# Row maxima of a causal attention: three of six part products, two tiles in the halves of the array

### Which function is being tuned?

```python
scores = jnp.einsum('bhqd,bhkd->bhqk', Q, K) / jnp.sqrt(jnp.float32(d_k))
causal = jnp.tril(jnp.ones((S, S), dtype=bool))
scores = jnp.where(causal, scores, -jnp.inf)
attn = jax.nn.softmax(scores, axis=-1)
out = jnp.einsum('bhqk,bhkd->bhqd', attn, V)
```

### What was edited?

The maxima are taken from three of the six part products (first by first, second by first, first by second part), on 48 rows. Two tiles, one on rows 0 to 47 and one on rows 64 to 111 from a second copy of the operands, are issued one behind the other into different banks. The first pass has four banks instead of three, the accumulator one instead of two; so the value sums of the two groups of query blocks share it, and each strip that is finished early is copied out on its own (five copies a head instead of two). Tiles are due in pairs, twice a round, over 92% of the rounds instead of 88%. The second pass keeps all six products.

```diff
@@
-    work = [sum(job[2] for job in jobs[:j + 1]) for j in range(len(jobs))]
-    job_end = [sum(w <= work[-1] * min(1.0, (g + 1) / R / 0.88) for w in work) for g in range(R)]
-    FS, NS, NE = 3, 3, 8
-    COPIES = (max(i for i, tiles in enumerate(rounds) if any(t[1] < 4 for t in tiles)), R - 1)
+    work = [sum(job[2] for job in jobs[:2 * j + 2]) for j in range(PAIRED)]
+    pair_end = [sum(w <= work[-1] * min(1.0, (g + 1) / (2 * R) / 0.92) for w in work) for g in range(2 * R)]
+    FS, NS, NE = 4, 3, 8
+    FIRST_END = [4 * p + 3 for p in range(4)]
+    READS = 5
...
+        q_upper = sb("q_upper", [P, 3, S], BF16)
+        k_upper = sb("k_upper", [P, 3, S], BF16)
...
-        acc_ps = ps("acc_ps", [P, 2, BANK])
+        acc_ps = ps("acc_ps", [P, BANK])
@@ tensor
-            def first_job(h, j):
-                qt, k0, width, diagonal, _ = jobs[j]
-                pe.wait_ge(first_read, h.past(J, max(0, j - FS + 1)))
-                done = pe.matmul(first_ps[:, j % FS, 0:width], q_rows[0:ROWS, h.slot, qt * P:(qt + 1) * P],
-                                 k_rows[0:ROWS, h.slot, k0:k0 + width], start=True, stop=diagonal is None)
-                if diagonal is not None:
-                    done = pe.matmul(first_ps[:, j % FS, diagonal:diagonal + P], ident_bf[:, :], mask_first[:, :],
-                                     start=False, stop=True)
-                done.then_inc(first_ready, 1)
+            def first_pair(h, i):
+                pe.wait_ge(first_read, h.past(J, max(0, 2 * i + 1 - FS + 1)))
+                for upper in range(2):
+                    j = 2 * i + upper
+                    qt, k0, width, diagonal, _ = jobs[j]
+                    q, k, row = ((q_rows, k_rows, 0), (q_upper, k_upper, 64))[upper]
+                    done = pe.matmul(first_ps[:, j % FS, 0:width], q[row:row + 3 * HD, h.slot, qt * P:(qt + 1) * P],
+                                     k[row:row + 3 * HD, h.slot, k0:k0 + width], start=True, stop=diagonal is None)
+                    if diagonal is None:
+                        done.then_inc(first_ready, 1)
+                for j in (2 * i, 2 * i + 1):
+                    diagonal = jobs[j][3]
+                    if diagonal is not None:
+                        pe.matmul(first_ps[:, j % FS, diagonal:diagonal + P], ident_bf[:, :], mask_first[:, :],
+                                  start=False, stop=True).then_inc(first_ready, 1)
@@ times_v
+                if g == 0:
+                    pe.wait_ge(acc_read, h.at(READS, 1))
+                elif g - 1 in FIRST_END:
+                    pe.wait_ge(acc_read, h.at(READS, 2 + FIRST_END.index(g - 1)))
@@ step
-                    for i in range(4):
-                        j = job_if_due(n, j, j < job_end[g])
-                        if i == 2:
-                            times_v(h, g)
-                            j = job_if_due(n, j, j < job_end[g])
-                        if g + 1 < R or not last:
-                            scores(m, t0 + i)
-                    while j < job_end[g]:
-                        j = job_if_due(n, j, True)
+                    for half in range(2):
+                        if g + 1 < R or not last:
+                            scores(m, t0 + 2 * half)
+                            scores(m, t0 + 2 * half + 1)
+                        if i < PAIRED:
+                            i = pairs_due(n, i, pair_end[2 * g + half])
+                        if half == 0:
+                            times_v(h, g)
@@ scalar
+                    if t % 4 == 2:
+                        copies()
...
+                if g in FIRST_END:
+                    p = FIRST_END.index(g)
+                    act.wait_ge(out_stored[0], h.past(4 * DMA, 0))
+                    act.wait_ge(pv_done, h.at(T, NE + 4 * g + p + 1))
+                    nc.scalar.copy(out_t[32 * p:32 * p + VW, 0, :], acc_ps[32 * p:32 * p + VW, :]).then_inc(acc_read, 1)
+                elif g == R - 1:
...
+                    nc.scalar.copy(out_t[:, 1, :], acc_ps[:, :]).then_inc(acc_read, 1)
@@ vector
-                    dve.wait_ge(first_ready, h.at(J, j + 1))
+                    if j % 2 == 0:
+                        dve.wait_ge(first_ready, h.at(J, j + 2))
```

More of the change, by code:

```diff
@@ L132, in attention @@
     J = len(jobs) + 1
+    PAIRED = len(jobs) // 2
     R, T = len(rounds), 4 * len(rounds)
-    work = [sum(job[2] for job in jobs[:j + 1]) for j in range(len(jobs))]
-    job_end = [sum(w <= work[-1] * min(1.0, (g + 1) / R / 0.88) for w in work) for g in range(R)]
-    FS, NS, NE = 3, 3, 8
-    COPIES = (max(i for i, tiles in enumerate(rounds) if any(t[1] < 4 for t in tiles)), R - 1)
-    LOADED = 7 * DMA
+    work = [sum(job[2] for job in jobs[:2 * j + 2]) for j in range(PAIRED)]
[3 more added lines that the diff above has]
+    READS = 5
+    LOADED = 13 * DMA
     with ExitStack() as ctx:
@@ L181, in load @@
                 q, k, n, full = q_rows[:, h.slot, :], k_rows[:, h.slot, :], h.index, loaded[h.slot]
[L182 to L185, removed]
+                qu, ku = q_upper[:, h.slot, :], k_upper[:, h.slot, :]
+                sp.dma_start(q[0:2 * HD], q_parts[n][0:2]).then_inc(full, DMA)
+                sp.dma_start(k[0:2 * HD], k_parts[n][0].partition_broadcast(2)).then_inc(full, DMA)
+                sp.dma_start(q[2 * HD:3 * HD], q_parts[n][0]).then_inc(full, DMA)
+                sp.dma_start(k[2 * HD:4 * HD], k_parts[n][1].partition_broadcast(2)).then_inc(full, DMA)
+                sp.dma_start(qu[64:64 + 2 * HD], q_parts[n][0:2]).then_inc(full, DMA)
+                sp.dma_start(ku[64:64 + 2 * HD], k_parts[n][0].partition_broadcast(2)).then_inc(full, DMA)
+                sp.dma_start(qu[64 + 2 * HD:64 + 3 * HD], q_parts[n][0]).then_inc(full, DMA)
+                sp.dma_start(ku[64 + 2 * HD:64 + 3 * HD], k_parts[n][1]).then_inc(full, DMA)
+                sp.dma_start(q[3 * HD:5 * HD], q_parts[n][1:3]).then_inc(full, DMA)
                 sp.dma_start(q[5 * HD:6 * HD], q_parts[n][0]).then_inc(full, DMA)
+                sp.dma_start(k[4 * HD:5 * HD], k_parts[n][0]).then_inc(full, DMA)
                 sp.dma_start(k[5 * HD:6 * HD], k_parts[n][2]).then_inc(full, DMA)
@@ L196, in store_out @@
             def store_out(h, s):
-                sp.wait_ge(acc_read, h.at(2, s + 3))
+                sp.wait_ge(acc_read, h.at(READS, 1 + (READS if s else READS - 1)))
                 for c in range(4):
@@ L210, in step @@
                 store_out(h, 1)
-            sp.sem_inc(acc_read, 2)
-            begin_at_one(sp, first_read, shift_stored, *out_stored)
+            begin_at_one(sp, acc_read, first_read, shift_stored, *out_stored)
             load(Head(0, 0))
@@ L264, in times_v @@
             def times_v(h, g):
+                if g == 0:
+                    pe.wait_ge(acc_read, h.at(READS, 1))
+                elif g - 1 in FIRST_END:
+                    pe.wait_ge(acc_read, h.at(READS, 2 + FIRST_END.index(g - 1)))
                 for p, (kt, c, start, _) in enumerate(rounds[g]):
-                    if kt == 0 and c in (0, S // BANK - 1):
-                        pe.wait_ge(acc_read, h.at(2, 1 + c // 4))
                     pe.wait_ge(exp_ready, h.at(T, NS + 4 * g + p + 1))
-                    pe.matmul(acc_ps[32 * p:32 * p + VW, c // 4, start:BANK], v_cols[:, h.slot, kt, :],
+                    pe.matmul(acc_ps[32 * p:32 * p + VW, start:BANK], v_cols[:, h.slot, kt, :],
                               exps[:, (4 * g + p) % NE, start:BANK], start=kt == 0, stop=kt == 4 * c + 3,
@@ L278, in start_second, with pairs_due @@
                     scores(h, t)
[L280 to L284, removed]
+            def pairs_due(h, i, due):
+                for n in range(i, due):
+                    first_pair(h, n)
+                return max(i, due)
             def step(h, last):
-                n, j = h.next(1), len(jobs) + 1 if last else 0
+                n, i = h.next(1), PAIRED + 1 if last else 0
                 if not last:
@@ L291, in step @@
                 for g in range(R):
-                    if j == len(jobs):
+                    if i == PAIRED:
                         turn_maxima(n)
-                        j += 1
+                        i += 1
                     if g + 1 == R and not last:
@@ L297, in step @@
                     m, t0 = (h, 4 * g + 4) if g + 1 < R else (n, 0)
-                    for i in range(4):
-                        j = job_if_due(n, j, j < job_end[g])
-                        if i == 2:
-                            times_v(h, g)
-                            j = job_if_due(n, j, j < job_end[g])
-                        if g + 1 < R or not last:
-                            scores(m, t0 + i)
-                    while j < job_end[g]:
-                        j = job_if_due(n, j, True)
+                    for half in range(2):
[5 more added lines that the diff above has]
+                        if half == 0:
+                            times_v(h, g)
             first = Head(0, 0)
```

(16 more changed lines are left out.)

### Where does the old version spend its time?

One profiled execution on the slowest core, in us unless ns is written; L12 is line 12 of the kernel. 1 busy time (PEld: TensorE's weight loads), 2 busy tenths in 40 slices (PEclk: granted clock), 3 DMA queues, 4 the chain that ended last, 5 costly groups with the idle time before them and its releaser, 6 DMA issues. The chain is left out here.

```text
span 6529.1 us, 101602 instructions
## 1 busy us (share of the span) xinstructions
PE 5865.2 (90%) x29700; PEld 2741.1 (42%) x29700; DVE 4215.3 (65%) x6934; ACT 2697.6 (41%) x5424; POOL 1252.0 (19%) x681
## 2 busy tenths in 40 slices
PE   7699999999997886999999999979897989678889
PEld 3223333333333552233333333336554555466655
DVE  5688787877862236887878878622345632798832
ACT  1046666666673221566666666732221111000011
POOL 1598700000000112000000000001131100577710
PEclk9789999999998997899999999989998999777799
DMA  6412200000002123000000000021101110000011
GB/s 182 123 57 79 67 19 30 17 30 21 27 4 89 55 83 122 23 23 29 18 30 17 30 24 24 4 82 50 48 10 54 39 47 29 27 20 19 20 37 32
DMA packets 216345, 283.99 MB, mean 43 GB/s; under 512 B 17186, under 2 KB 188196, under 8 KB 207140
## 3 DMA queue, kind: packets, MB, share of 16 engines
q1 hardware_dynamic: 198180, 246.14, 12.1%
q0 software_dynamic: 4064, 25.18, 1.1%
q10 hardware_dynamic: 13600, 6.56, 0.3%
HBM read 183.19 MB, written 94.11 MB: 42 GB/s over the span
## 5 line engine op out<-in xcount | busy, mean ns | idle before, releaser
L351 DVE TENSOR_REDUCE a_piece_max<-a_first_ps 128x1 f32<-128x512 f32 (+3 forms) x4608 | 2676.2, 640 | 643.5 <-PE a_first_ps L244 397.5
L323 ACT ACTIVATE a_exps<-a_second_ps 128x512 f32<-128x512 f32 (+3 forms) x4608 | 2243.0, 566 | 1306.1 <-PE a_second_ps L257 809.1
L241 PE MATMUL a_first_ps<-a_k_rows,a_q_rows 96*128 96x512 bf16 (+3 forms) x4608 | 1730.7, 379 | 129.9 <-DMA a_v_cols<-v_cols 98.3
L257 PE MATMUL a_second_ps<-a_q_rows,a_k_rows 98*128 98x512 bf16 (+3 forms) x4608 | 1557.6, 365 | 41.1 <-ACT a_exps L323 27.5
L270 PE MATMUL a_acc_ps<-a_exps,a_v_cols 128*32 128x512 f32 (+3 forms) x9216 | 1213.6, 572 | 0.0
L241 PEld LDWEIGHTS a_first_ps<-a_k_rows,a_q_rows 96*128 96x128 bf16 x4608 | 449.7, 98 | 1410.7 <-DVE a_piece_max L351 1060.4
L257 PEld LDWEIGHTS a_second_ps<-a_q_rows,a_k_rows 98*128 98x128 bf16 x4608 | 444.5, 98 | 589.0 <-ACT a_exps L323 332.0
L888 POOL MEMSET m_spread<- 16x256 f32 x2 | 0.6, 302 | 3038.0 <-POOLq L1960 3038.0
L1034 PE MATMUL f_up_ps<-f_xt,f_wi 128*128 128x512 f32 x896 | 406.7, 597 | 9.8 <-DMA f_bias_out<-in_L_ffn_down_bias_dram 9.8
L1045 PE MATMUL f_y_ps<-f_wd,f_act_t 128*128 128x256 f32 x1792 | 392.1, 379 | 0.0
L1045 PEld LDWEIGHTS f_y_ps<-f_wd,f_act_t 128*128 128x128 f32 x1792 | 338.3, 190 | 46.5 <-issue 1.9
(11 more groups left out here) (216 smaller groups left out, 5322.0 us busy)
## 6 DMA issues: line engine op xcount, KB each, us to landing
v_cols<-p_v_tiles SPq DMA_DIRECT2D x16, 1024.0 KB, 7.1
a_v_cols<-v_cols SPq DMA_DIRECT2D x32, 512.0 KB
f_raw<-x SPq DMA_DIRECT2D x32, 512.0 KB, 4.5
q_parts<-p_parts SPq DMA_DIRECT2D x32, 384.0 KB, 2.7
k_parts<-p_parts SPq DMA_DIRECT2D x32, 384.0 KB, 2.8
a_q_rows<-q_parts SPq DMA_DIRECT2D x32, 384.0 KB
a_k_rows<-k_parts SPq DMA_DIRECT2D x32, 384.0 KB
x<-f_y SPq DMA_DIRECT2D x24, 512.0 KB, 3.2
```

The lines of the kernel that those rows point to most:

```text
L241: done = pe.matmul(first_ps[:, j % FS, 0:width], q_rows[0:ROWS, h.slot, qt * P:(qt + 1) * P], k_rows[0:ROWS, h.slot, k0:k0 + width], start ...
L257: done = pe.matmul(second_ps[:, slot, start:BANK], k_rows[0:ROWS + 2, h.slot, kt * P:(kt + 1) * P], q_rows[0:ROWS + 2, h.slot, q0 + start: ...
L323: nc.scalar.activation(exps[:, t % NE, start:BANK], second_ps[:, t % NS, start:BANK], ACT.Exp, scale=HD ** -0.5).then_inc(exp_ready, 1)
L351: nc.vector.reduce_max(piece_max[:, qt, piece:piece + 1], first_ps[:, j % FS, 0:width], AX.X).then_inc(first_read, 1)
```

### How long did it take before?

| | |
|---|---|
| time, median of 3 runs (lowest to highest) | 6534.62 us (6534.36 to 6534.98) |
| the profiled execution: its span | 6529.1 us |
| TensorE matmul, busy | 5865.2 us (90%) |
| VectorE, busy | 4215.3 us (65%) |
| ScalarE, busy | 2697.6 us (41%) |
| first-pass matmuls (line 241) | 1730.7 us busy |
| second-pass score matmuls (line 257) | 1557.6 us busy |
| value products (line 270) | 1213.6 us busy |
| first-pass reductions on VectorE (line 351) | 2676.2 us busy |
| exponentials on ScalarE (line 323) | 2243.0 us busy |

### What was predicted before the run?

TensorE bounds the attention at 102.6 us a head; 13.4 - 9 - 2 = 2.4 us, plus 0.7 us of waits, gives 3.1 us x 30 mixed heads = 93 us less: 6440 us, 6270 to 6640.

### Faster or slower?

Run time went up by 3.4%.

| | before | after |
|---|---|---|
| time, median | 6534.49 us (6534.28 to 6534.98, 4 runs) | 6757.61 us (6753.76 to 6768.63, 4 runs) |
| ratio to before, 95% interval | | 1.0344 [1.0329, 1.0359] |
| the profiled execution: its span | 6529.1 us | 6752.0 us |
| mixed stretch of the first attention, from the first head's transposed maxima to the last head's | 1563.2 us | 1660.4 us |
| the same, second attention | 1560.2 us | 1653.3 us |

The account below looks back on a forecast made before the run.

Parts of the forecast that it names:

- 13.4 - 9 = 4.4 us a head: Interleaved attention heads: 13.4 us saved by overlapping row halves, less 9 us for added changes of the array's shape.
- The two row halves share the array and save about 13.4 us a head: First-pass pairs on TensorE: a pair costs the wider tile once, dropping about 61 full-tile times a head, 13.4 us.
- Each change of the array's shape costs about 0.09 us, 9 us a head: TensorE, into and out of the halves: a round's two changes become five; 33 rounds x 3 x 0.09 us.
- Three more copies delay value sums by about 2 us a head: Copies out of the one accumulator bank, 0.59 us each, can delay value sums: about 2 us.
- Waits for VectorE shrink by 0.7 us with the fourth bank: Mixed heads: some waits for VectorE, 0.24 us in the round shown, should go with the fourth bank: 0.7 us.
- The strongest way to the other side: Halves don't overlap, or each shape change drains the array 0.2 us: about 4 us a head longer, 6655 us; slower 0.34.
- the bound of 11 us a head: VectorE needs about 86 us a head for reductions, so at most some 11 of 102.6 us can be won.
- the 6260 us: Time that VectorE's floor gives, about 6260 us, if changes into the row halves cost nothing.

### Why was the prediction wrong?

The forecast was 6440 us, 93 us less than before; measured were 6757.61 us, 223 us more. The main cause is that TensorE now waits. The largest part stands at the end of each head's first pass, where TensorE waits for the row maxima to be stored and its clock falls: with that wait taken away (the two rows of the queries that hold the maxima left at zero) the kernel took 6641.49 us, 116 us less. The expected gain stayed small as well: the forecast had the halves at 13.4 - 9 = 4.4 us a head, 132 us in 30 heads; with both tiles of a pair in the full array, all else changed, the kernel took 6807.65 us, so they bring 50 us. That kernel has the columns and the changes of shape of the kernel before and is 273 us slower, so the loss lies in the other parts of the change.

- *The two row halves share the array and save about 13.4 us a head.* Right. Their matmuls start at the same time; the count of columns gives 12.9 us. With both tiles put one behind the other into the same half the kernel took 7176.27 us, 419 us more (14.0 us in each of 30 heads, of which up to 2.8 us are a lower clock in that run, by an estimate from the mean granted clocks).
- *Each change of the array's shape costs about 0.09 us, 9 us a head.* Right in kind and nearly in size. 0.32 us stand between starts where neighbours of one shape have 0.22. A head has 119 more changes, not 99, since pairs with a diagonal are followed by a mask in the full array; that is 11.3 us by the count. The two runs that differ in the shape alone (7176.27 against 6807.65 us) give 12.3 us at most, and 8.2 us if the lower clock of the first is taken off. So this is the main reason that the expected gain didn't come: the price of the shapes is nearly as large as what the overlap saves. The Trainium skill, page "TensorEngine Tiling (Array Packing)", section "Key Properties", says that a change of tiling mode drains TensorE; the trace agrees in that each change costs some 0.10 us, and doesn't show whether a drain is what takes them.
- *Three more copies delay value sums by about 2 us a head.* Right in the order of work before: one accumulator put into the kernel before cost 50 us, 1.7 us in each of 30 heads. In the changed kernel weight loads waited less for the copies (18.2 us in all, against 32.6 us in that run), so there it may cost less.
- *Waits for VectorE shrink by 0.7 us with the fourth bank.* This is the step that failed. The sum had only terms for TensorE's own work, took the waits as nearly fixed, and let them shrink. The 0.24 us that it went by stand in a row of weight loads; the matmuls of the kernel before did not wait for a bank at all in the mixed heads of the first attention, so there was nothing to win. After the change they wait 32.5 us there, 2.2 us a head, and with the waits at the end of the first pass 5.6 us a head where it was 0.2. The likely reason is the hand-over in twos: the four banks are two pairs, a pair needs two of them free at once, and VectorE waits for two full ones (it was idle 888.4 us before its reductions instead of 643.5). No run took this away alone.
- *Not in the sum at all: what hangs on the end of the first pass.* The forecast used the 92% of the rounds as VectorE's share of a head, and not for what comes behind. The last tiles are now due in round 34 of 36 instead of round 32, and the maxima go through TensorE, VectorE and a store before the next head's scores can start. Before, 6.6 us lay between the last maximum and these scores, and other work filled them; after, it is 4.2 us, TensorE stands 2.2 us of it waiting for the store, and 6.8 us of each head or more run at half the clock. This is the main measured loss, the 116 us above. Pulling the first pass forward again (pairs due over 88% of the rounds) removed the wait for the store and didn't help, 6783.78 us: TensorE waited for VectorE's banks, 4.3 instead of 2.2 us a head, and 1.84 instead of 0.91 us for the maxima, because the program puts their transposition straight behind the last pair there and other work behind it. An order that puts the transposition off was not run. The Trainium skill, page "TensorE: Matmul & The Clock Gate", section "Why this matters for your kernels", advises against idle gaps of TensorE between bursts, since the clock then falls; the trace agrees with the direction, though the gaps here are shorter than those that the page warns of: 0.5 behind a stretch busy 4.75 of 6.80 us, 1.00 behind one busy 6.24 of 6.70 us. In the run with 88% it fell for 3.4 us behind the wait of 1.84 us.
- *Also not in the sum: the operands' second copy.* The first load of each attention took 9.3 and 11.0 us longer with nothing to hide it: 20 us.

The parts of the loss, taken as independent: 116 us for the wait for the stored maxima with its clock, up to 50 us for the single accumulator, 20 us for the first loads. Some 37 us or more are left; the traces show waits for the pairs' banks and 2 us for each last head, and no run took these apart.

*The strongest way to the other side* was sought in halves that don't overlap or drain for 0.2 us. Neither was so; the loss came from waits. Its price of 4 us a head (6655 us) doesn't follow from the forecast's own terms either: without the overlap a head gets 10.3 us longer, about 6844 us, and with 0.2 us a change 7.7 us longer, about 6766 us. That the second lies near the measured time is chance, since a change cost 0.10 us. In the same way the bound of 11 us a head and the 6260 us don't agree: 86 us over 92% of the rounds leave 9.1 us a head, which is what 6260 us goes by.

### What carries over to other kernels?

Price a smaller array shape by the visit, not by the matmul: with one pair a visit, two changes of 0.10 us ate nearly all of the 0.22 us that the overlap saved. By these numbers several pairs in a row would earn more; no run tried it. When a change moves the end of one pass later, follow what hangs on that end (here a maximum, its transposition, a store, 4.2 us) and count how much other work still covers it. A fourth bank did not take waits away where banks were handed over in twos: there were none for a bank before, and 2.2 us a head after.

### What did the runs show of the hardware?

- Two 48-row matmuls in the lower and the upper half start within 0.01 us of each other and take the time of one (0.39 us each), with different banks and different weights.
- A change of the array's shape costs 0.09 to 0.10 us of start-to-start time (0.31 to 0.32 us between starts instead of 0.22) from full array to half, from half to full, and into the column strips; into the strips it is no more from a half than from the full array (0.53 and 0.52 us from the start of a sequence of two matmuls).
- At the end of each interleaved first pass the granted clock went from 1.00 to 0.50 during a wait of TensorE of 2.2 us, for 6.8 us in most heads, and the distance of 0.22 us between full-width scores became 0.40 to 0.43 us. With that wait taken away it fell in 4 of 15 heads, as before the change.
